# A CIN and tower kernel on eight cores: W1's loads moved behind the first fields, the fold add moved to GpSimd, pair products spread, the last tile summed on VectorE

## The chip, the cores and the metric

One Trainium2 chip; the same program runs on its eight cores, each on its own 128 of the 1024 rows, with no traffic between cores. The time is the device time of the slowest core, in microseconds (us). A core has TensorE (PE, matrix products into PSUM), VectorE (DVE), ScalarE (ACT), GpSimd (POOL) and SyncE (SP, which here only issues transfers). Each engine runs its own list of instructions in order and waits on semaphores.

## The reference, cut to what matters

32 table lookups give every row a field matrix x0 of 32 fields by 32 dims. Two layers follow, then a small tower:

```
z1[b, h, m, d] = x0[b, h, d] * x0[b, m, d]
cur1[b, n, d]  = relu(sum over h, m of z1 * filter_0[h, m, n])        # 32*32 products -> 128 units
z2[b, h, m, d] = x0[b, h, d] * cur1[b, m, d]
cur2[b, n, d]  = relu(sum over h, m of z2 * filter_1[h, m, n])        # 32*128 products -> 128 units
z = concat(sum over d of cur1, sum over d of cur2)                    # 256 numbers a row
y = relu(relu([z, dense] @ W_top1 + b1) @ W_top2 + b2) @ W_top3
```

Everything is float32.

## The kernel before

**Tiles.** A core's 128 rows are eight slabs of 16 rows; 16 rows by 32 dims are 512 columns (`COLS`). A slab is four tiles of 128 columns. In layer 2 a tile takes eight *steps*, and a step handles four of the 32 fields h: so 32 steps a slab and 256 in all. "s" below is the step in its slab (0 to 31), "k" that in its tile (0 to 7).

**Layer 2, one step.** PE multiplies a tile of cur1 by 512 columns of W1 (`layer2`, L970 to L972). The float32 product is made of three products of a high and a low part: `w1_hi` with `cur1_hi`, `w1_lo` with `cur1_hi`, `w1_hi` with `cur1_lo`. The result stands in one of six PSUM banks (`MIX_BANKS`); step s + 6 can't begin before step s has been taken out. Taking it out means scaling by x0. The role strings say who does it: "A" is ScalarE (`multiply`, L624, four activations into a slot of `prod`), "D" is VectorE (`multiply_add`, L800, four multiply-adds onto slot 0). A tile "ADADADAD" has its last D at k = 7, "ADADAADA" at k = 6 and five A's instead of four.

**Summing a tile.** When a tile's D's are done, GpSimd issues a transfer that adds two slots onto two others (`add_slots`, L542). Then it finishes the tile before (`add_rest`): a 128x512 add (L551), for a tile with five A's one more (L555), and two folds (L528, L533). VectorE adds the result to the slab's sum (`add_tile`, at k = 3 of a later tile). Tile 30 is summed by GpSimd alone (`add_product`, L517, L521). Tile 31, the last, is shared: one add on GpSimd (`LAST_ADDS`, L517), the rest by matmuls with the identity on PE (`sum_last_tile`, L1031), the folds on VectorE (`fold_last`, L830, L833), and PE adds these too (L1034). The last `sum_layer2` (L982) and the tower follow.

**Layer 1.** For slabs 0 and 1 x0 is turned over and multiplied on VectorE (L738), transposed on PE (L921) and copied out. From slab 2 on SP writes the gathered fields to DRAM and reads them back as `window` and `base`, and VectorE multiplies these into `pairs` (`multiply_pairs`, L749: four products of 128x512, and for slabs 2, 4 and 6 a last one, L755, which serves two slabs). PE then multiplies `pairs` by the folded filter `w0` (`layer1`, L949), between layer 2's steps.

**The order.** Nothing is scheduled at run time. `LEAD` says how many steps ahead of its slab each piece of layer 1 is put into an engine's list: `"pairs": [50, 46, 42, 38, 34]` puts the products of slab n at s = 14, 18, 22, 26 and 30 of the second slab before it, or of the one before. `due(step, work)` yields what belongs behind a step.

**The front.** SP loads the ids, piece 0 of W1 (512 KB, two steps' columns each of four pieces), the folds of filter 0 (512 KB) and their tails. GpSimd gathers slab 0 in two halves of two gathers. Each half is turned (L720, L738) on VectorE, transposed on PE, copied out, and multiplied by `w0` (L931). VectorE makes `w0` by adding the folds (L847, L848). ScalarE rounds W1 into `w1_hi` (`round_w1`, L604) and VectorE makes `w1_lo` (`low_w1`, L701); the lists `W1_HIGH` and `W1_LOW` say how many of the eight are done before which half. PE runs 48 transposes of the identity before its first real work (`WARM_UP`, L987).

## Time and profile before

Three runs: 250.8, 250.85 and 251.56 us, median 250.85. The profiled execution took 250.88 us; its slowest core, core 3, spans 248.7 us from its first to its last instruction, so 2.18 us lie around the span.

| core 3, span 248.7 us | busy us | share | instructions |
|---|---|---|---|
| PE (matmul) | 235.8 | 95% | 1020 |
| VectorE | 188.5 | 76% | 591 |
| ScalarE | 176.6 | 71% | 607 |
| GpSimd | 164.3 | 66% | 177 |
| L749, pair products, 24 of 128x512 | 27.7 | mean 1.154 | 24 |
| L551, GpSimd adds of 128x512 | 47.9 | mean 1.595 | 30 |

Busy PE is not PE at its peak: a matmul's end is modelled, and records overlap. What counts is the distance from one start to the next. An instruction that waits for a lock or a port is counted as busy while it waits, so a group whose mean is far above its shortest record is worth a look. "Idle before" an instruction names what released it.

### The profile page before, as it was taken

The numbers are of one execution on the slowest core, as the hardware profiler recorded it, in microseconds if no ns is written. First come the engines' busy times: TensorE is split into PE (matmuls) and PEld (weight loads), VectorE is DVE, ScalarE is ACT, GpSimd is POOL, SyncE is SP. The second block draws the span as 40 slices with busy tenths as digits, with TensorE's granted clock in tenths as the row PEclk, the third lists the DMA queues.
The fourth block names the chain that finished last, engine by engine and source line by source line (L and its number), as shares of the span: only waits on it lengthen the run. The fifth ranks groups of instructions, "written<-read, shape, count | busy, mean of one in ns | idle before, by whom it ended". The sixth has DMA issues, their size and how long they took to land.

```text
span 248.7 us, 3885 instructions; the slowest of 8 cores (245.0 to 248.7 us)
## 1 busy us (share of the span) xinstructions
PE 235.8 (95%) x1020; PEld 180.8 (73%) x1020; DVE 188.5 (76%) x591; ACT 176.6 (71%) x607; POOL 164.3 (66%) x177
## 2 busy tenths in 40 slices
PE   7798899999997999899997999899998999999996
PEld 7676775777775778676765778676886778888875
DVE  0489984898599767996699758996699639698921
ACT  2369773967897669966886569966896589986701
POOL 5337265689939986669959974777638562968830
PEclk9999999999999999999999999999999999999998
DMA  3690197569494458894594558964425431655000
GB/s 84 183 227 10 35 189 193 105 146 281 96 256 89 90 108 155 225 284 93 92 272 85 93 105 170 245 116 86 87 42 107 93 71 30 124 106 109 0 3 0
DMA packets 13672, 30.36 MB, mean 122 GB/s; under 512 B 2273, under 2 KB 4354, under 8 KB 13650
## 3 DMA queue, kind: packets, MB, share of 16 engines
q0 software_dynamic: 5344, 16.26, 35.8%
q1 hardware_dynamic: 8306, 13.86, 19.7%
q8 instruction: 8, 0.13, 0.2%
q14 instruction: 14, 0.11, 0.1%
HBM read 13.59 MB, written 0.79 MB: 58 GB/s over the span
## 4 chain that ended last, share of the span: by engine, by line
PE 52%; DVE 21%; issue 10%; ACT 7%; POOL 5%; DMA 4%; POOLq 1%; DVEq 0%
DVE prod L800 15%; PE mix L970 12%; PE mix L972 11%; PE mix L971 11%; PE layer_ps L949 8%; ACT prod L624 6%; DVE pairs L749 2%; DMA land<-in_table,idx 2%; DMA prod<-prod 2%; PE layer_ps L941 2%; PE mix L1012 1%; POOL part L551 1%; PE layer_ps L931 1%; DVE cur_lo L775 1%; PE layer_ps L921 1%
## 5 line engine op out<-in xcount | busy, mean ns | idle before, releaser
L624 ACT ACTIVATE prod<-mix,x 128x128 f32<-128x128 f32 x420 | 116.9, 384 | 33.8 <-PE mix L972 32.7
L970 PE MATMUL mix<-w_hi,cur_hi 128*128 128x512 f32 x256 | 113.6, 444 | 5.9 <-DVE prod L800 5.5
L800 DVE SCALAR_TENSOR_TENSOR prod<-mix,x,prod 128x128 f32<-128x128 f32 x348 | 95.9, 341 | 30.0 <-PE mix L972 15.8
L971 PE MATMUL mix<-w_lo,cur_hi 128*128 128x512 f32 x256 | 100.2, 392 | 0.0
L972 PE MATMUL mix<-w_hi,cur_lo 128*128 128x512 f32 x256 | 100.2, 392 | 0.0
L970 PEld LDWEIGHTS mix<-w_hi,cur_hi 128*128 128x128 f32 x256 | 48.1, 188 | 26.3 <-DVE prod L800 11.4
L971 PEld LDWEIGHTS mix<-w_lo,cur_hi 128*128 128x128 f32 x256 | 48.2, 188 | 15.1 <-issue 6.7
L542 POOL DMA_DIRECT2D prod<-prod x30 | 27.9, 930 | 46.1 <-DVE prod L800 38.6
L972 PEld LDWEIGHTS mix<-w_hi,cur_lo 128*128 128x128 f32 x256 | 48.0, 188 | 10.5
L551 POOL TENSOR_TENSOR part<-prod 128x512 f32<-128x512 f32 x30 | 47.9, 1595 | 3.8 <-DMA prod<-prod 3.8
L624 ACT ACTIVATE prod<-mix,x_twice 128x128 f32<-128x128 f32 x140 | 38.9, 394 | 9.7 <-PE mix L972 9.0
L501 POOL DMA_INDIRECT land<-in_table,idx x32 | 33.8, 1056 | 13.6 <-DVE turning L738 5.7
L800 DVE SCALAR_TENSOR_TENSOR prod<-mix,x_twice,prod 128x128 f32<-128x128 f32 x116 | 31.9, 341 | 9.1 <-PE mix L972 5.1
L749 DVE TENSOR_TENSOR pairs<-window,base 128x512 f32<-128x512 f32 x24 | 27.7, 1154 | 0.0
L528 POOL TENSOR_TENSOR folded<-part 128x256 f32<-128x256 f32 x31 | 24.3, 784 | 4.4
L949 PE MATMUL layer_ps<-pairs,w 128*128 128x512 f32 x48 | 24.5, 590 | 0.0
L555 POOL TENSOR_TENSOR part<-part,prod 128x512 f32<-128x512 f32 x13 | 18.0, 1387 | 1.9
L533 POOL TENSOR_TENSOR cur<-folded 128x128 f32<-128x128 f32 x31 | 16.4, 529 | 2.4
L949 PEld LDWEIGHTS layer_ps<-pairs,w 128*128 128x128 f32 x48 | 9.0, 188 | 2.1
L604 ACT ACTIVATE w_hi<-prod 128x512 fp32r<-128x512 f32 x8 | 4.6, 622 | 6.4 <-DMA prod<-in_w 6.4
L987 PE MATMUL sums_ps<-ident 128*128 128x128 f32 x48 | 7.6, 335 | 1.5 <-POOL ident L571 1.5
L987 PEld LDWEIGHTS sums_ps<-ident 128*128 128x128 f32 x48 | 7.4, 178 | 1.5 <-POOL ident L571 1.5
(79 smaller groups left out, 126.0 us busy)
## 6 DMA issues: line engine op xcount, KB each, us to landing
prod<-prod POOLq DMA_DIRECT2D x30, 512.0 KB, 4.9
window<-fields_scratch SPq DMA_DIRECT2D x24, 256.0 KB, 5.9
prod<-in_w SPq DMA_DIRECT2D x4, 512.0 KB, 5.5
base<-fields_scratch SPq DMA_DIRECT2D x6, 256.0 KB, 3.7
top<-in_top SPq DMA_DIRECT2D x2, 512.0 KB, 8.1
fields_scratch<-land SPq DMA_DIRECT2D x12, 64.0 KB
base_last<-fields_scratch SPq DMA_DIRECT2D x9, 64.0 KB, 3.9
window_last<-fields_scratch SPq DMA_DIRECT2D x9, 64.0 KB, 3.3
```

The lines of the kernel that those rows point to most:

```text
L501: nc.gpsimd.indirect_dma_start(out=land[:, g, :], out_offset=None, in_=table, in_offset=bass.IndirectOffsetOnAxis(ap=idx[:, g:g + 1].bitca ...
L528: nc.gpsimd.tensor_tensor(folded[:], part[:, tile % 2, 0:2 * UNITS], part[:, tile % 2, 2 * UNITS:], ALU.add).then_inc(folds_done, 1)
L542: nc.gpsimd.dma_start(slots[:, 0:half], slots[:, half:], accum_op=ALU.add).then_inc(slots_added[tile % 2], 16)
L551: nc.gpsimd.tensor_tensor(total, mine[0], mine[1], ALU.add).then_inc(sums_done, 1)
L555: nc.gpsimd.tensor_tensor(total, total, more, ALU.add).then_inc(sums_done, 1)
L624: op = nc.scalar.activation(prod[:, tile % PROD_TILES, i, cols], mix[(n * STEPS + s) % MIX_BANKS][:, cols], ACT.Copy, scale=scale_of(n, j, h))
L749: nc.vector.tensor_tensor(by_tile(pairs[:, n % 2, i, :]), by_row(window[:, n % 2, i, :]), by_row(base[:, n % 2, :]), ALU.mult).then_inc(pa ...
L800: nc.vector.scalar_tensor_tensor(so_far, mix[(n * STEPS + s) % MIX_BANKS][:, cols], scale_of(n, j, h), so_far, ALU.mult, ALU.add).then_inc ...
L949: nc.tensor.matmul(layer1_ps[:], filter0(t), pairs[:, n % 2, t, :], start=(t == 0), stop=False)
L970: nc.tensor.matmul(bank[:], hi, w1_hi[:, cols], start=True, stop=False)
L971: nc.tensor.matmul(bank[:], hi, w1_lo[:, cols], start=False, stop=False)
L972: nc.tensor.matmul(bank[:], lo, w1_hi[:, cols], start=False, stop=True).then_inc(mix_done, 1)
```

## The change

Five edits.

1. **Loads of W1.** Piece 0 is issued after half 0's gathers have landed, the other three after half 1's. The rounding and the low parts follow later too: `W1_HIGH` becomes `[0, 2, 6]`, and the last two chunks of ScalarE come behind steps 0 and 2 (`W1_HIGH_AT`), those of VectorE behind step 1 (`W1_LOW_AT`). `WARM_UP` goes from 48 to 38.
2. **The folds.** GpSimd adds them, behind its fourth gather, and VectorE keeps only the tails' add.
3. **Roles of slab 0.** Its tile 0 becomes "ADADAADA": one D less, one A more.
4. **Pairs.** From slab 4 on, every six steps: s = 4, 10, 16, 22 and 28. Slab 3 keeps its old places.
5. **The last tile.** VectorE makes both adds of the four slots that GpSimd and PE shared; PE sums slot 0 alone, and begins the tower's third chunk before it waits for the folds.

```diff
-FIRST_ROLES = ["ADADADAD"] * 3 + ["ADADAADA"]
+FIRST_ROLES = ["ADADAADA", "ADADADAD", "ADADADAD", "ADADAADA"]
-LAST_ADDS = 1
 LEAD = {
-    "pairs": [50, 46, 42, 38, 34], "last high": [31], "last low": [29],
+    "pairs": [60, 54, 48, 42, 36], "last high": [29], "last low": [26],
...
+    EARLY + 1: LEAD | {"pairs": [50, 46, 42, 38], "multiply": [], "copy": [], "transpose": []},
-WARM_UP = 48
+WARM_UP = 38
-W1_HIGH = [2, 4, 6]
-W1_LOW = [2, 4]
+W1_HIGH = [0, 2, 6]
+W1_HIGH_AT = {0: 6, 2: 7}
+W1_LOW = [2, 4, 6]
+W1_LOW_AT = {1: [6, 7]}
 # SP
-            read_w1(0)
             sp.dma_start(folds[:], folds_in).then_inc(fold_loaded, 16)
             sp.dma_start(tails[:], tails_in).then_inc(fold_loaded, 16)
             sp.wait_ge(gathered_half[0], 16 * HALF_GATHERS)
-            read_w1(1)
+            read_w1(0)
             sp.wait_ge(gathered_half[1], 16 * HALF_GATHERS)
-            for i in range(2, W1_PIECES):
+            for i in range(1, W1_PIECES):
                 read_w1(i)
 # GpSimd
             for g in range(SLAB_GATHERS):
                 gather(g)
+            pool.wait_ge(fold_loaded, 16 * 2)
+            nc.gpsimd.tensor_tensor(w0[:, 0:FULL, :], folds[:, 0, :, :], folds[:, 1, :, :], ALU.add).then_inc(w0_ready, 1)
...
-                for i in range(LAST_ADDS):
-                    add_product(LAST_TILE, i)
 # VectorE, fold_last
-                dve.wait_ge(sums_done, sums_before(LAST_TILE) + LAST_ADDS)
+                mine = [prod[:, LAST_TILE % PROD_TILES, a, :] for a in range(len(a_steps(LAST_TILE)))]
+                dve.wait_ge(folds_done, 2 * (LAST_TILE - 2) + 1)
+                dve.wait_ge(prods_done, prods_before(ALL_TILES))
+                for i, more in enumerate(mine[2:]):
+                    if i > 0:
+                        dve.wait_ge(last_added, i)
+                    nc.vector.tensor_tensor(added, mine[1] if i == 0 else added, more, ALU.add).then_inc(last_added, 1)
+                dve.wait_ge(last_added, len(mine) - 2)
                 dve.wait_ge(folds_done, 2 * LAST_TILE)
...
 # PE, sum_last_tile
-                for i in slots:
...
+                for u in range(GROUP):
+                    pe.wait_ge(macs_done, macs_before(ALL_TILES) - GROUP + u + 1)
+                    nc.tensor.matmul(total, ident[:], prod[:, LAST_TILE % PROD_TILES, 0, u * UNITS:(u + 1) * UNITS],
+                                     start=(u == 0), stop=False)
+                begin_mlp1(range(begun[1], begun[2]))
                 pe.wait_ge(last_folded, 2)
```

VectorE's list in a slab without a last product (during slab 3, the products of slab 5), before. The first row is the turn of x0 behind s = 3, "prod<-mix" x4 is one D step, and "pairs" are the products.

```order
L729 STREAM_TRANSPOSE x<-land 128x128
L761 TENSOR_TENSOR pairs_last<-pairs,pairs_last 32x512
L800 SCALAR_TENSOR_TENSOR prod<-mix,x,prod 128x128 x8
L781 TENSOR_REDUCE sum<-cur 128x16
L800 SCALAR_TENSOR_TENSOR prod<-mix,x,prod 128x128 x8
L823 SCALAR_TENSOR_TENSOR sums_ps<-cur,sums_ps 128x128
L800 SCALAR_TENSOR_TENSOR prod<-mix,x,prod 128x128 x4
L749 TENSOR_TENSOR pairs<-window,base 128x16x4x8
L800 SCALAR_TENSOR_TENSOR prod<-mix,x,prod 128x128 x4
L749 TENSOR_TENSOR pairs<-window,base 128x16x4x8
```

The same place now:

```order
L731 STREAM_TRANSPOSE x<-land 128x128
L751 TENSOR_TENSOR pairs<-window,base 128x16x4x8
L802 SCALAR_TENSOR_TENSOR prod<-mix,x,prod 128x128 x4
L763 TENSOR_TENSOR pairs_last<-pairs,pairs_last 32x512
L802 SCALAR_TENSOR_TENSOR prod<-mix,x,prod 128x128 x4
L783 TENSOR_REDUCE sum<-cur 128x16
L802 SCALAR_TENSOR_TENSOR prod<-mix,x,prod 128x128 x4
L751 TENSOR_TENSOR pairs<-window,base 128x16x4x8
L802 SCALAR_TENSOR_TENSOR prod<-mix,x,prod 128x128 x4
L825 SCALAR_TENSOR_TENSOR sums_ps<-cur,sums_ps 128x128
```

The first two products now stand behind s = 3 and s = 9, where the first two stood behind s = 14 and s = 17.

VectorE's list in the front, from the turning of half 0 on, before ("w<-folds" is the fold add, "w_lo" a low part of W1):

```order
L738 TENSOR_TENSOR turning<-x_twice 128x2x16
L847 TENSOR_TENSOR w<-folds 128x512
L848 TENSOR_TENSOR w_tail<-tails 16x128
L742 COPY pairs<-mix 128x256 x2
L720 STREAM_TRANSPOSE x_twice<-land 128x2x32 x2
```

and now:

```order
L740 TENSOR_TENSOR turning<-x_twice 128x2x16
L856 TENSOR_TENSOR w_tail<-tails 16x128
L744 COPY pairs<-mix 128x256 x2
L722 STREAM_TRANSPOSE x_twice<-land 128x2x32 x2
L740 TENSOR_TENSOR turning<-x_twice 128x2x128 x4
```

The 128x512 add is gone from this list; nothing else moved here. Further on, where layer 2 begins, VectorE's list was

```order
L767 SCALAR_TENSOR_TENSOR cur_lo<-sums_ps,cur_hi 128x256
L701 TENSOR_TENSOR w_lo<-prod,w_hi 128x512 x4
L800 SCALAR_TENSOR_TENSOR prod<-mix,x_twice,prod 128x128 x8
L872 TENSOR_TENSOR w<-last_folds 128x256
L720 STREAM_TRANSPOSE x_twice<-land 128x4x32 x2
L738 TENSOR_TENSOR turning<-x_twice 128x4x128
```

and is now

```order
L769 SCALAR_TENSOR_TENSOR cur_lo<-sums_ps,cur_hi 128x256
L703 TENSOR_TENSOR w_lo<-prod,w_hi 128x512 x2
L802 SCALAR_TENSOR_TENSOR prod<-mix,x_twice,prod 128x128 x4
L703 TENSOR_TENSOR w_lo<-prod,w_hi 128x512 x2
L802 SCALAR_TENSOR_TENSOR prod<-mix,x_twice,prod 128x128 x4
L882 TENSOR_TENSOR w<-last_folds 128x256
```

Two of the four low parts moved behind the D of step 1; ahead of slab 1's turning stands the same work in another order.

## Rows read from the trace of the kernel before

**Rows 1.** Profile page, part 4: the chain that ended last, by engine.
```profile
PE 52%; DVE 21%; issue 10%; ACT 7%; POOL 5%; DMA 4%; POOLq 1%; DVEq 0%
```

**Rows 2.** Waits of PE: waiting line, what ended it; us, times, longest.
```profile
PE mix L970 <- DVE prod L800: 5.5, 6, 1.4
```

**Rows 3.** Timeline of PE: start, us, instruction, count, [idle before <- releaser].
```profile
25.60 0.44 PE L921 MATMUL layer_ps<-ident,turning 128*128 128x128 f32 x2 [1.47 <-DVE turning L738]
...
78.30 0.50 PE L970 MATMUL mix<-w_hi,cur_hi 128*128 128x512 f32 x1 [1.41 <-DVE prod L800]
...
105.38 0.50 PE L970 MATMUL mix<-w_hi,cur_hi 128*128 128x512 f32 x1 [0.89 <-DVE prod L800]
...
187.79 0.50 PE L970 MATMUL mix<-w_hi,cur_hi 128*128 128x512 f32 x1 [0.81 <-DVE prod L800]
```

**Rows 4.** Chain in order of time, 107 to 113 us: start, us, what.
```profile
107.04 0.23 PE mix L970
...
109.08 0.86 PE layer_ps L949 x2
```

**Rows 5.** Timeline of VectorE and GpSimd, 99 to 107 us.
```profile
99.79 2.15 DVE L800 SCALAR_TENSOR_TENSOR prod<-mix,x,prod 128x128 f32<-128x128 f32 x8
...
101.86 2.43 DVE L749 TENSOR_TENSOR pairs<-window,base 128x512 f32<-128x512 f32 x1
...
102.12 1.62 POOL L551 TENSOR_TENSOR part<-prod 128x512 f32<-128x512 f32 x1
...
103.88 1.54 POOL L555 TENSOR_TENSOR part<-part,prod 128x512 f32<-128x512 f32 x1
```

**Rows 6.** Line L749, all 24: duration ns least/median/most.
```profile
L749 DVE TENSOR_TENSOR pairs<-window,base x24: 674/682/2433, 42.3 to 184.4; 128x512 f32<-128x512 f32 x24
```

**Rows 7.** Timeline of the front, all engines.
```profile
4.65 1.00 POOL L501 DMA_INDIRECT land<-in_table,idx  x1 [0.27 <-issue]
...
9.39 1.28 SPq L434 DMA_DIRECT2D prod<-in_w  x3
9.40 0.37 DVE L720 STREAM_TRANSPOSE x_twice<-land 128x64 f32<-128x64 f32 x2 [9.40 <-DMA land<-in_table,idx]
9.80 1.53 DVE L738 TENSOR_TENSOR turning<-x_twice 128x256 f32<-128x256 f32 x5
...
11.25 0.68 DVE L847 TENSOR_TENSOR w<-folds 128x512 f32<-128x512 f32 x1
...
11.86 0.27 DVE L848 TENSOR_TENSOR w_tail<-tails 16x128 f32<-16x128 f32 x1
```

**Rows 8.** Tile land, first 26 us: a gather's issue to its landing.
```profile
DMA to landing us min/median/max: 2.4/3.1/6.9
```

**Rows 9.** Timeline of SP and VectorE in slab 3: slab 5's windows, x0's turn.
```profile
98.10 2.49 SPq L456 DMA_DIRECT2D window<-fields_scratch  x4
...
109.57 0.29 DVE L729 STREAM_TRANSPOSE x<-land 128x128 f32<-128x128 f32 x1
```

**Rows 10.** Tile window, all 24 loads: issue to landing.
```profile
DMA to landing us min/median/max: 4.0/5.9/6.9
```

**Rows 11.** Timeline of the tail, all engines.
```profile
236.41 0.28 DVE L823 SCALAR_TENSOR_TENSOR sums_ps<-cur,sums_ps 128x128 f32<-128x128 f32 x1
...
236.77 0.46 POOL L533 TENSOR_TENSOR cur<-folded 128x128 f32<-128x128 f32 x1
...
238.49 0.42 DVE L830 TENSOR_TENSOR folded<-part 128x256 f32<-128x256 f32 x1 [1.80 <-POOL part L517]
...
240.34 0.40 PE L982 MATMUL sums_ps<-small,acc 128*128 128x16 f32 x2
```

**Rows 12.** Spans and mean granted clock of the cores.
```profile
core 0: 246.3 us, clock 1.000
...
core 3: 248.7 us, clock 0.993
```

**Rows 13.** Core 1, stretch 11.20 to 14.60: busy PE, PEld, DVE, ACT, POOL; clock; DMA.
```profile
11.20:14.60 3.40, 3.40 (x11) 2.60 (x11) 3.37 (x12) 1.63 (x4) 1.15 (x1) 0.50 1.20 318
```

More of the change, by code:

```diff
@@ L355, in build_program @@
         folds_done = sem("folds_done")
+        last_added = sem("last_added")
         last_folded = sem("last_folded")
@@ L666, in _ @@
             finish_first(HALVES - 1)
-            for k in range(W1_HIGH[HALVES], TILE_STEPS):
-                round_w1(k)
             for n in range(SLABS):
@@ L672, in _ @@
                         multiply(n, s)
+                    if n * STEPS + s in W1_HIGH_AT:
+                        round_w1(W1_HIGH_AT[s])
                     if n * STEPS + s == W0_HIGH_AT:
@@ L846, in _ @@
             dve.wait_ge(fold_loaded, 16 * 2)
-            nc.vector.tensor_tensor(w0[:, 0:FULL, :], folds[:, 0, :, :], folds[:, 1, :, :], ALU.add).then_inc(w0_ready, 1)
             nc.vector.tensor_tensor(w0_tail[:], tails[:, 0, :], tails[:, 1, :], ALU.add).then_inc(w0_ready, 1)
@@ L857, in _ @@
             split_first(1)
-            for k in range(W1_LOW[1], TILE_STEPS):
+            for k in range(W1_LOW[1], W1_LOW[2]):
                 low_w1(k)
@@ L865, in _ @@
                         multiply_add(n, s)
+                    for late in W1_LOW_AT.get(n * STEPS + s, []):
+                        low_w1(late)
                     if k == ADD_AT and tile >= ADD_LAG:
@@ L1021, in sum_last_tile @@
             def sum_last_tile():
-                products, total = len(a_steps(LAST_TILE)), layer1_ps[:, 0:UNITS]
-                slots = [*range(LAST_ADDS + 2, products), 0]
-                for i in slots:
-                    if i > 0:
-                        pe.wait_ge(prods_done, prods_before(LAST_TILE) + i + 1)
-                    for u in range(GROUP):
-                        if i == 0:
-                            pe.wait_ge(macs_done, macs_before(ALL_TILES) - GROUP + u + 1)
-                        nc.tensor.matmul(total, ident[:], prod[:, LAST_TILE % PROD_TILES, i, u * UNITS:(u + 1) * UNITS],
-                                         start=(i == slots[0] and u == 0), stop=False)
+                total = layer1_ps[:, 0:UNITS]
+                for u in range(GROUP):
[3 more added lines that the diff above has]
+                begin_mlp1(range(begun[1], begun[2]))
                 pe.wait_ge(last_folded, 2)
@@ L1043, in _ @@
             sum_last_tile()
-            begin_mlp1(range(begun[1], begun[2]))
             sum_layer2(GROUPS - 1)
```

## The prediction

> **What bounds the kernel now.** I read the page first, then PE's waits, PE's timeline at those waits, and VectorE and GpSimd just before them.
>
> By the chain that ended last PE holds 52% of the span and VectorE 21% [rows 1]. So PE sets the pace, and the question is where VectorE holds it up. PE's waits name one large item: layer 2's first matmul waits for VectorE's products six times, 5.5 us in all, 1.4 at most [rows 2]. The timeline puts the big ones at 78.30, 105.38 and 187.79 us [rows 3], each at the second step of a slab. Two more like the latter two lie at 133.86 and 160.83 and are within the 5.5. When nothing waits, PE starts a matmul every 0.23 us [rows 4], so a step is 0.69.
>
> Why VectorE is late there is seen just before. A pair product needs 0.68 us, but the longest took 2.43 [rows 6]. The one at 101.86 lasted until 104.29; GpSimd's add L551 ran from 102.12 to 103.74 [rows 5]. The product ended 0.55 after that add, so it got nowhere while the add ran. It stood behind s = 26, right after a tile's last D, which is what sets GpSimd's next adds going. The following D began at 104.22 instead of 102.5, and 1.2 us later PE stood at 105.38.
>
> The Trainium skill ("SBUF — State Buffer", section "Who interferes with whom") says that a VectorE instruction with two inputs in SBUF and a GpSimd instruction that reads SBUF exclude each other, and that the first to issue holds the port for its whole length. The exclusion agrees with the 2.43; that the first wins doesn't, by these records: the product started 0.26 ahead and lost.
>
> At the front PE waits 1.47 us at 25.60 for VectorE's turning of slab 1 [rows 3]. At the end VectorE waits 1.80 us for GpSimd's add of the last tile [rows 11].
>
> **Pairs every six steps.** Nothing is added: as many products, earlier. What decides is the slack around them. Six banks let VectorE be some steps late before PE feels it: six steps are 4.1 us, less about 0.9 for a step's own matmuls. Between s = 6 and s = 17 PE also does layer 1, four times 0.86 us [rows 4], so there steps come slowly; from s = 17 to s = 32 they come at 0.69, 16 steps in 11.0 us.
>
> In this fast stretch VectorE has seven D's (eight are 2.15 us for two steps, so 1.07 each [rows 5]): 7.5 us, and some 1.2 of small things, an estimate that is the same in both. Before, three products of 0.60 and a collision of 1.75 (2.43 less 0.68) came on top: 12.3 us against 11.0, plus a fourth in every second slab. That is a debt of 1.3 to 1.9 us, which with the slack already in use by s = 17 comes out as waits of 0.8 to 1.4 idle. Now one product is left there, s = 22, and in every second slab that of s = 28: 9.3 to 9.9 us, and with a collision at s = 28 up to 11.7. The first is below 11.0, the last is above it by less than the banks' slack.
>
> The collision itself doesn't go. Step 10 stands to tile 0's last D as step 26 stood to tile 2's, so I expect about 2.4 us there. If the second GpSimd add (1.54, [rows 5]) goes first as well, it is 3.9. But from s = 10 to s = 17 PE needs seven steps and three layer-1 products, 4.8 + 2.6 = 7.4 us, and VectorE has only three D's. So it is paid from idle time.
>
> The gain: slab 3 keeps its old places, so the wait at 78.30 stays (1.41 of the 5.5). The other five are 4.1 idle. Records of matmuls last about 0.39 while starts lie 0.23 apart, so each idle hides another 0.16: 4.1 + 5 x 0.16 = 4.9 us. Bounds: 0, if PE finds the debt elsewhere in the slab, and 5.4, with small waits that don't show as idle. I take 4.9, since seven D's and one product fit on rows alone.
>
> Do the data come in time? Slab 5's products now stand behind x0's turn, which was at 109.57 [rows 9]. Without the wait at 105.38 (0.89 + 0.16) it is at 108.5, so the product wants its windows at about 108.8. The loads are issued from 98.10 to 100.6 [rows 9] and land within 6.9 us [rows 10], by 107.5. A front that gets faster moves both. The margin is 1.3 us, and s = 4 is ahead of the slow stretch, so being a little late is free.
>
> **The front.** Half 0's second gather is issued at 4.65 and VectorE starts at 9.40 when it has landed [rows 7], 4.75 later; the least is 2.4, the median 3.1 [rows 8]. Ahead of it in the queues stand 512 KB of W1 and 512 KB of folds. With W1 gone I expect the landing at 4.65 + 2.4 to 3.1 = 7.1 to 7.8, so 1.6 to 2.3 earlier.
>
> From 9.40 to the end of the tails' add VectorE needed 2.73 us (11.86 + 0.27 less 9.40). The fold add leaves, 0.61 from start to start [rows 7]. It comes back in another way: GpSimd does it after its fourth gather, at 4.65 + 3 x 1.27 = 8.4 (1.00 for a gather and 0.27 idle [rows 7]), and that is in the middle of the five turning products (1.53), which have two SBUF inputs. The nearest row for the add is L551, 1.62 [rows 5]. So VectorE is held up 1.3 to 1.6: 2.73 - 0.61 + 1.5 = 3.6, which ends at 10.7 to 11.4 instead of 12.13, 0.7 to 1.4 earlier. By the skill's page the exclusion holds for any such pair, whoever wins; without it the front would gain 2 and more.
>
> Then W1. Its pieces 1 to 3 are issued as before, at about 9.4 [rows 7], but now with piece 0 ahead, so they land up to one piece later; the rounding behind steps 0 and 2 and the low parts behind step 1 are there for that. Ahead of slab 1's turning VectorE has the same instructions in another order (four low parts, two D's), so the wait at 25.60 moves and doesn't shrink. Bounds for the front: +1.5, and -1 if W1's last piece holds VectorE up by more than was won. I take 1.0, the middle of 0.7 to 1.4.
>
> The A more in tile 0 costs GpSimd one add (about 1.5 us) and delays gathers of slab 3 by it; that lies beside slack in slab 1, and I take 0.
>
> The shorter warm-up removes 10 transposes that PE did while it waited, so 0 by itself.
>
> **The tail.** VectorE's last D step and the add behind it end at 236.69 [rows 11]. Two adds of 0.68 [rows 6] end at 238.1; if the first has to wait for GpSimd's L533 (until 237.23), at 238.6. The folds began at 238.49. So -0.1 to +0.4. The tower's two matmuls that stood between the folds' sum and L982 at 240.34 now come ahead, 0.2. I take 0.3 together.
>
> **The sum.** 4.9 + 1.0 + 0.3 = 6.2 us. The profiled execution took 250.88 (median 250.85): 244.7.
>
> **The rivals.**
>
> *The debt only moves.* VectorE's total is unchanged, the collision recurs at s = 10, and each slab keeps about half its wait, at another step. For: 2.43 is in the nature of the place. Against: the seven D's and one product above. 250.88 - 2.5 - 1.0 - 0.3 = 247.1.
>
> *The front turns into a loss.* W1's last piece comes a piece later, VectorE waits for it with D's queued behind, and GpSimd's add still holds up the turning: -1.0 instead of +1.0, 246.7. For: W1 now competes with nothing less than before. Against: the pieces behind the first are issued at the same time.
>
> *Slower.* The windows come too late. VectorE would stand at s = 4 with D's queued behind it and PE waiting for their banks. Slab 5 and slab 7 have the tightest margin; after 1.3 us of margin and some 3 us of banks each further us is lost, twice. To eat up 6.2 us each load must be 4.3 + 3.1 = 7.4 us late: 251.3 at 7.7. For: SP's queue has six loads of the last rows ahead of the windows. Against: they landed before the need, and their gathers move with it.
>
> *A core with two clock losses.* Core 3 spans 2.4 us more than core 0 at a lower mean clock [rows 12]; core 1 ran at 0.50, the level of 1.2 GHz, from 11.2 to 14.6 [rows 13], after PE had stood idle behind the warm-up. With fields that come earlier but a turning that is held up, and a tail with fewer matmuls, more cores may lose it at both ends: 1.5 more, 246.2. The Trainium skill ("TensorE: Matmul & The Clock Gate", Part 1) says that idleness brings the slow level back, which these rows bear out.
>
> **Chances.** Forecast, 243.5 to 245.6: 0.55. Debt moves: 0.17. Front a loss: 0.10. Two clock losses: 0.10. Slower: 0.05. Nothing comes of it, about 250: 0.03. A measurement here can tell 0.3%, 0.75 us, from no change. Faster 0.92, same 0.03, slower 0.05. The range 243.0 to 247.7 takes in the forecast and most of the next three, and leaves out about 0.17.
>
> **What would show it.** PE's waits for VectorE's products should fall from 5.5 us to about 1.5, one of them at the second step of slab 2. The pair products' longest should still be above 2 us, now behind s = 10. x0's first turn should start at 7.1 to 7.8, and one of the turning products last over 1 us beside GpSimd's add. Layer 2 should begin about 1 us earlier. VectorE's fold of the last tile should start within 0.5 us of its old distance from its last D. I am wrong if PE waits at s = 1 of slabs 3 to 6 as before, or if a product behind s = 4 waits for its windows.

## The result: 1.0% faster, where 2.5% was forecast

The changed kernel takes 248.41 us (median of eight runs, 246.92 to 249.25); the kernel before, run beside it, 250.66. The ratio is 0.9898, 95% interval 0.9878 to 0.9919. The forecast was 244.7 with a range of 243.0 to 247.7: right in the direction, 3.7 us too low. The profiled execution took 247.98 us, 1.8 of it around the span of the slowest core, core 5. Executions in which the cores of one die were granted a lower clock throughout, and which took 6 to 12% longer, are left out of every median and ratio here.

Spans and mean granted clock of two cores, after (rows 12 are those of before):

```profile
core 0: 244.0 us, clock 1.000
...
core 5: 246.2 us, clock 0.986
```

**The middle did more than forecast.** PE's waits in core 5, after: waiting line, what ended it; us, times, longest (rows 2 before; three lines of the front, the same within 0.1 before and after, are left out).

```profile
...
PE mix L980 <- DVE prod L802: 1.4, 1, 1.4
PE mix L980 <- issue: 1.3, 1, 1.3
...
PE layer_ps L1040 <- DVE cur L842: 0.9, 1, 0.9
PE mix L980 <- DVE w_lo L703: 0.6, 1, 0.6
PE layer_ps L931 <- ACT pairs L640: 0.4, 1, 0.4
PE sums_ps L992 <- DVE acc L825: 0.4, 1, 0.4
```

Of six waits for VectorE's products (5.5 us) one is left, 1.4, the one at s = 1 of slab 2. From the start of step 96 to that of step 255 PE now needs 124.77 us in seven cores (124.81 in core 0), against 130.83 in core 3 before (129.43 to 130.89 in its other cores): 6.06 less in the slowest cores, where 4.9 was forecast. The collision itself is still there. Line L751, all 24 pair products (rows 6 before), duration ns least/median/most, and the idle time ahead of them:

```profile
L751 DVE TENSOR_TENSOR pairs<-window,base x24: 651/802/2446, 45.1 to 178.1; 128x512 f32<-128x512 f32 x24
...
  DMA window<-fields_scratch: 0.9, 2
```

The longest, 2446 ns, is one that was not moved: slab 3's product in its old place, behind s = 26 of slab 1. The wait that is left comes behind it:

```profile
76.48 2.45 DVE L751 TENSOR_TENSOR pairs<-window,base 128x512 f32<-128x512 f32 x1
...
80.02 0.50 PE L980 MATMUL mix<-w_hi,cur_hi 128*128 128x512 f32 x1 [1.41 <-DVE prod L802]
```

Of the products that were moved, the longest takes 1.8 to 3.0 us, by core, in seven cores the one behind s = 10, and PE feels none of it. Two products wait 0.9 us in all for their windows: the first of slab 2 (0.70) and the first of slab 7, behind s = 4 of slab 5 (0.18 here, up to 1.26 in other cores). PE feels none of that either.

**The front gave nothing, and PE waits in new places.** Timeline of the front, core 5, after (rows 7 before): start, us, engine, line, [idle before <- releaser].

```profile
7.33 5.45 SPq L437 DMA_DIRECT2D prod<-in_w  x4
7.33 0.37 DVE L722 STREAM_TRANSPOSE x_twice<-land 128x64 f32<-128x64 f32 x2 [7.33 <-DMA land<-in_table,idx]
7.74 3.12 DVE L740 TENSOR_TENSOR turning<-x_twice 128x256 f32<-128x256 f32 x5
8.18 1.28 POOL L581 TENSOR_TENSOR w<-folds 128x512 f32<-128x512 f32 x1
...
16.36 1.15 ACT L606 ACTIVATE w_hi<-prod 128x512 fp32r<-128x512 f32 x2 [0.89 <-DMA prod<-in_w]
...
17.40 0.50 PE L980 MATMUL mix<-w_hi,cur_hi 128*128 128x512 f32 x1
...
18.93 1.16 ACT L606 ACTIVATE w_hi<-prod 128x512 fp32r<-128x512 f32 x2 [1.42 <-DMA prod<-in_w]
...
21.74 0.50 PE L980 MATMUL mix<-w_hi,cur_hi 128*128 128x512 f32 x1 [1.33 <-issue]
...
23.98 0.50 PE L980 MATMUL mix<-w_hi,cur_hi 128*128 128x512 f32 x1 [0.57 <-DVE w_lo L703]
```

Half 0 is turned at 7.33 instead of 9.40 (in four cores at 7.1 to 7.6, in the other four only at 8.4 to 8.6, against 8.8 to 9.8 before), and layer 2 begins at 17.40. But ScalarE waits twice for W1 (0.89 and 1.42), and PE stands at step 4 (21.74) and step 6 (23.98). From step 0 to step 96 the eight cores need 85.8 to 88.5 us, against 84.9 to 85.3 before.

**The tail became longer, not shorter.** The end of core 5, after (rows 11 before; L544 issues the last accumulating transfer, L553 is the first add that needs it):

```profile
221.52 0.88 POOL L544 DMA_DIRECT2D prod<-prod  x1 [0.22 <-POOL cur L535]
...
226.67 1.29 POOL L553 TENSOR_TENSOR part<-prod 128x512 f32<-128x512 f32 x1 [1.51 <-DMA prod<-prod]
...
232.22 1.17 DVE L836 TENSOR_TENSOR part<-prod 128x512 f32<-128x512 f32 x1
...
234.28 0.42 DVE L839 TENSOR_TENSOR folded<-part 128x256 f32<-128x256 f32 x1
...
235.09 0.49 PE L1040 MATMUL layer_ps<-cur,ident 128*128 128x128 f32 x2 [0.95 <-DVE cur L842]
...
235.96 0.49 PE L992 MATMUL sums_ps<-small,acc 128*128 128x16 f32 x2 [0.38 <-DVE acc L825]
```

PE stands 0.95 and 0.38 us there. Before, it stood once, for half as long:

```profile
PE layer_ps L1034 <- DVE cur L833: 0.5, 1, 0.5
```

Then the clock goes. Windows of the same core: us, PE busy (x) PEld busy (x) DVE busy (x) ACT busy (x) POOL busy (x), PEclk, DMA share, GB/s.

```profile
235.00:236.00 1.00, 0.53 (x3) 0.34 (x3) 0.52 (x3) 0.00 (x0) 0.00 (x0) 1.00 0.00 0
236.00:237.00 1.00, 1.00 (x5) 0.78 (x5) 0.00 (x0) 0.28 (x1) 0.00 (x0) 0.56 0.00 0
237.00:238.00 1.00, 1.00 (x4) 0.78 (x4) 0.00 (x0) 0.00 (x0) 0.00 (x0) 0.50 0.00 0
```

The granted clock drops to 0.50, the level of 1.2 GHz, after those gaps. In the tail of the profiled executions that happened in one core of eight before and in six of eight after. From step 255's start to the end core 5 needs 16.1 us, against 14.2 in core 3 before (with a fall) and 12.7 to 12.8 in its other cores (without).

For the slowest cores, before and after: start of step 96 from 103.65 to 105.33 (+1.7), steps 96 to 255 -6.06, the rest +1.8. That is -2.5, the difference of the spans.

### The profile page after: what moved, and what is told of

Its sections match the earlier page's. It is cut to its first block, busy times and chain, and to the rows that moved or that the text cites. A ratio compares the mean times of both kernels' runs of the same rounds, so it can differ in the third digit from the quotient of the medians.

```text
span 246.2 us, 3851 instructions; the slowest of 8 cores (242.5 to 246.2 us)
## 1 busy us (share of the span) xinstructions
PE 234.7 (95%) x1002; PEld 181.1 (74%) x1002; DVE 190.0 (77%) x588; ACT 176.3 (72%) x611; POOL 166.6 (68%) x178
## 4 chain that ended last, share of the span: by engine, by line
PE 79%; DVE 8%; issue 6%; DMA 3%; ACT 2%; SPq 0%
PE mix L980 22%; PE mix L981 21%; PE mix L982 21%; PE layer_ps L959 8%; DVE prod L802 4%; DMA prod<-in_w 2%; PE layer_ps L951 2%; PE mix L1022 1%; DVE w_lo L703 1%; ACT prod L626 1%; PE mix L1060 1%; DVE pairs L751 1%; PE layer_ps L931 1%; DVE part L836 1%; DMA ids_sb<-in_ids_t 1%
## 5 line engine op out<-in xcount | busy, mean ns | idle before, releaser
L544 POOL DMA_DIRECT2D prod<-prod x30 | 28.1, 936 | 39.3 <-DVE prod L802 33.1
L553 POOL TENSOR_TENSOR part<-prod 128x512 f32<-128x512 f32 x30 | 48.1, 1603 | 3.7 <-DMA prod<-prod 3.7
L626 ACT ACTIVATE prod<-mix,x_twice 128x128 f32<-128x128 f32 x144 | 40.0, 400 | 9.7 <-PE mix L982 9.2
L503 POOL DMA_INDIRECT land<-in_table,idx x32 | 34.6, 1080 | 13.1 <-DVE turning L740 3.4
L802 DVE SCALAR_TENSOR_TENSOR prod<-mix,x_twice,prod 128x128 f32<-128x128 f32 x112 | 31.1, 341 | 9.9 <-PE mix L982 5.5
L530 POOL TENSOR_TENSOR folded<-part 128x256 f32<-128x256 f32 x31 | 25.2, 814 | 4.4
L751 DVE TENSOR_TENSOR pairs<-window,base 128x512 f32<-128x512 f32 x24 | 26.3, 1097 | 0.9 <-DMA window<-fields_scratch 0.9
L557 POOL TENSOR_TENSOR part<-part,prod 128x512 f32<-128x512 f32 x14 | 19.7, 1404 | 2.0
L535 POOL TENSOR_TENSOR cur<-folded 128x128 f32<-128x128 f32 x31 | 14.9, 482 | 2.4
L640 ACT ACTIVATE pairs<-mix 128x256 f32<-128x256 f32 (+1 forms) x6 | 2.2, 384 | 8.7 <-PE mix L931 8.5
```

Of the source, the lines that this page charges most:

```text
L503: nc.gpsimd.indirect_dma_start(out=land[:, g, :], out_offset=None, in_=table, in_offset=bass.IndirectOffsetOnAxis(ap=idx[:, g:g + 1].bitca ...
L530: nc.gpsimd.tensor_tensor(folded[:], part[:, tile % 2, 0:2 * UNITS], part[:, tile % 2, 2 * UNITS:], ALU.add).then_inc(folds_done, 1)
L544: nc.gpsimd.dma_start(slots[:, 0:half], slots[:, half:], accum_op=ALU.add).then_inc(slots_added[tile % 2], 16)
L553: nc.gpsimd.tensor_tensor(total, mine[0], mine[1], ALU.add).then_inc(sums_done, 1)
L557: nc.gpsimd.tensor_tensor(total, total, more, ALU.add).then_inc(sums_done, 1)
L626: op = nc.scalar.activation(prod[:, tile % PROD_TILES, i, cols], mix[(n * STEPS + s) % MIX_BANKS][:, cols], ACT.Copy, scale=scale_of(n, j, h))
```

## The experiments

My theory after the traces: the pairs are worth 5 to 6 us, the late pieces of W1 and a tail that lets the clock fall give half of it back. The rivals stand with each run. The ratio of each is to the kernel before, run beside it on the same chip.

### The pairs alone

```diff
 # the kernel before, with
-    "pairs": [50, 46, 42, 38, 34], "last high": [31], "last low": [29],
+    "pairs": [60, 54, 48, 42, 36], "last high": [29], "last low": [26],
+    EARLY + 1: LEAD | {"pairs": [50, 46, 42, 38], ...},
```

> The kernel before with one of the edits alone: the new places of the pairs (and of the last chunk's split, and slab 3's own list). Theory A (the pairs took about 6 us out of the middle, and the front and the tail of the changed kernel each gave something back): the front and the tail stay as before, so the time is near 250.7 - 6.1 = 244.6 us, 0.975 of before, well under the changed kernel's 248.4. From step 255's start to the end of the span 12.7 us in most cores, steps 96 to 255 in about 124.8 us. Rival B (whatever lies ahead, the clock falls in the tail when TensorE comes to it without stalls in the middle, so the gain of the middle is paid back there): 247 us or more, with TensorE at clock 0.5 in the tail of most cores.

Measured: 245.77 us, 0.9799 (0.9773 to 0.9825), 2.0% or some 5 us faster, and so 1.0% better than all five edits together. Steps 96 to 255 take 124.77 us in every core, steps 0 to 96 84.9. Two of PE's waits in core 3:

```profile
PE mix L978 <- DVE prod L806: 1.4, 1, 1.4
PE layer_ps L1042 <- DVE cur L839: 0.5, 1, 0.5
```

Theory A, though its 244.6 was 1.2 too low. In cores whose clock held, the median span went from 246.0 to 240.3 us, but the slowest core's mean clock was under 0.990 in five of the six executions, where the kernel before came that low in one of 29. So 6.1 us of the middle came out as 5. In the profiled execution, the slowest of the six, five of the eight tails had a fall of the clock (1.5 us each).

### The old loads of W1; the old tail

```diff
 # front_old: the changed kernel, with
-FIRST_ROLES = ["ADADAADA", "ADADADAD", "ADADADAD", "ADADAADA"]
+FIRST_ROLES = ["ADADADAD"] * 3 + ["ADADAADA"]
-WARM_UP = 38
+WARM_UP = 48
 # and W1's loads, W1_HIGH and W1_LOW as before
 # tail_old: the changed kernel, with fold_last, sum_last_tile and
 # GpSimd's add_product(LAST_TILE, 0) as before
```

> The changed kernel with the edit of W1's loads undone: W1's pieces are issued as before, with the old places of their rounding, the old first list of roles and 48 warm-up transposes; GpSimd still adds the folds, the pairs and the last tile are as changed. Theory A (the late pieces of W1 starve steps 4 and 6): the waits at steps 4 and 6 go, step 96 starts 1 to 2 us earlier in the slowest core; the tail stays slow, so about 248.4 - 1.5 = 246.9 us, 0.984 of before. Rival B (the front loses because GpSimd's add of the folds slows VectorE's products for half 0): the waits go no further than to another place, step 96 starts where it does in the changed kernel, and the time is within 0.3% of 248.4.

> The changed kernel with the last tile's edit undone: GpSimd makes the one addition, TensorE sums the last slot and slot 0 with 16 instructions, and the third chunk of the first MLP layer is begun behind the sum. Theory A (TensorE's 0.95 us without work ahead of the last sum is what the clock falls after, and a stretch at 1.2 GHz costs 1.4 to 2.8 us): from step 255's start to the end 12.7 us in nearly all cores, no stretch at 0.5 in the tail of most; the slowest core gives about 246.2 us, 0.982 of before. Rival B (the tail is slow for the additions' own time on VectorE and the clock falls anyway, since the middle now runs without stalls): clock 0.5 still in the tail of five or six cores, about 0.4 us gained, 248.0 us.

Measured: the old loads 245.80 us, 0.9807 (0.9779 to 0.9836), 1.1 us better than theory A; the old tail 247.29, 0.9865 (0.9832 to 0.9897), nearer to its rival B, with a fall in three of the eight profiled tails. With the old loads (and the old roles) the waits at steps 4 and 6 are gone and steps 0 to 96 take 84.9 to 85.3 us. But the tail surprised me. I measure it here from step 255's start to ScalarE's last activation, in cores where the clock held. Before, and in the run of the pairs alone, it is 10.9 us. The changed tail code takes 10.4 with the old front and 10.9 to 11.1 with the new one; the old tail code takes 11.5 with the new front. So VectorE's adds do save 0.45 us, and something in the front's edits costs the tail 0.5 to 0.6, 200 us later. Neither theory had that.

The trace points at a cause. GpSimd's add L553 of the tile before last waits for its accumulating transfer, 512 KB. With the new front, from that transfer's issue to the add 5.15 us pass (221.52 to 226.67 above). In the kernel before it was 4.6; there, core 3's add reads:

```profile
230.51 1.28 POOL L551 TENSOR_TENSOR part<-prod 128x512 f32<-128x512 f32 x1 [1.01 <-DMA prod<-prod]
```

1.51 against 1.01 of waiting. In that stretch there is one packet that isn't the transfer's own. The queues of core 5, after, 224.0 to 226.4 us (packets, MB, share of 16 engines):

```profile
q14 instruction: 1, 0.01, 0.8%
```

One load of 8 KB of instructions, 5.2 us ahead of step 255, among the transfer's last packets. The packets' own times agree: of the transfer's packets of 4096 bytes, one that starts 0.3 us after the load's end takes 532 ns, where most take some 333, and the one that starts behind it ends last, 3.77 us ahead of step 255. All others have ended 4.3 us ahead of it, as all do in the kernel before. In the kernels with a fast tail it comes 7.4 to 7.7 us ahead, as the transfer begins. VectorE has four multiply-adds fewer in slab 0 with the new roles, so its loads may come later. That was the new theory, and the runs on the roles test it.

### TensorE kept busy in the tail

```diff
 # tail_warm: the changed kernel, with
                 begin_mlp1(range(begun[1], begun[2]))
+                fill(4)     # matmuls ident x ident into the bank of the fourth chunk
                 pe.wait_ge(last_folded, 2)
...
             sum_last_tile()
+            fill(1)
             sum_layer2(GROUPS - 1)
```

> The changed kernel with 4 more matmuls of the identity (into the bank that the fourth chunk of the first MLP layer takes next) where TensorE waits for the folded tile, and 1 more where it waits for the last addition to the sum; their results are overwritten. Nothing else differs, and VectorE keeps its additions. Theory A (the fall of the clock comes from the gap in TensorE's work): no stretch at 0.5 in the tail of most cores, 13.1 us from step 255's start to the end, about 246.5 us, 0.983 of before. Rival B (the additions' own time or their collisions with GpSimd make the tail slow): nothing gained, 248.4 us, with the clock as it was or the added matmuls in the way by up to 0.3 us.

Measured: 245.18 us, 0.9801 (0.9776 to 0.9825): 1.0% better than the changed kernel, by five matmuls that compute nothing (theory A had 246.5). Timeline of PE, core 0 (L1036 is the fill, x8 and x2 its records):

```profile
232.91 1.16 PE L1036 MATMUL mix<-ident 128*128 128x128 f32 x8
234.10 0.49 PE L1048 MATMUL layer_ps<-cur,ident 128*128 128x128 f32 x2
234.43 0.39 PE L1036 MATMUL mix<-ident 128*128 128x128 f32 x2
234.97 0.40 PE L992 MATMUL sums_ps<-small,acc 128*128 128x16 f32 x2 [0.16 <-DVE acc L825]
```

No core's clock fell in the tail, and the tail of an undisturbed core is no shorter than in the changed kernel (10.9 to 11.1 us). So the gain is the clock's alone, theory A. All executions say the same: 5 of 40 cores have a mean clock under 0.997, against 46 of 64 in the changed kernel, and the median span of the others is 241.9 against 242.0 us.

### The roles

```diff
 # roles_old: the changed kernel, with
-FIRST_ROLES = ["ADADAADA", "ADADADAD", "ADADADAD", "ADADAADA"]
+FIRST_ROLES = ["ADADADAD"] * 3 + ["ADADAADA"]
 # roles_only: the kernel before, with the opposite change
 # pad_dve: the changed kernel, with, on VectorE in slab 0,
+                    if n * STEPS + s == 12:
+                        for i in range(6):
+                            nc.vector.memset(pad[:, i:i + 1], 0.0)
```

> The changed kernel with its first list of roles alone put back (tile 0 has four products of ScalarE and four of VectorE again, not five and three). Theory A: with the roles as changed VectorE runs through four instructions fewer, which moves the 8 KB load of instructions on DMA queue 14 from 7.7 us ahead of step 255 into the last accumulating transfer of GpSimd, whose slowest part then lands some 0.6 us late; with the old roles the load moves out again, GpSimd's last tile but one is folded 7.3 us behind its step as in the kernel before, and the tail takes 12.2 us where the clock doesn't fall; about 247.5 us, 0.987 of before. Rival B: GpSimd is late in the tail because of the late pieces of W1 and their splits themselves, whatever the roles; the tail keeps its 13.1 us, and since ScalarE's order in slab 0 was made for the new roles the waits at steps 4 and 6 are as long or longer: 248.4 us or more.

> The changed kernel with 6 one-column memsets of an unused tile added to VectorE in slab 0 (step 12), nothing else. Theory A: what the changed roles cost is that VectorE has a step less, so that its 8 KB load of instructions comes 2.5 us later and falls into GpSimd's last accumulating transfer; six instructions more move the load back by about as much, ahead of that transfer's last packets, the transfer's end goes from 3.75 to 4.35 us ahead of step 255, and the tail and the time are those with the old roles: 12.2 us where the clock doesn't fall, about 245.4 us, 0.979 of before. Rival B: the roles cost by themselves (a fifth product of ScalarE in tile 0 and what GpSimd adds for it): nothing changes, 248.4 us, 0.990.

> The kernel before with the new first list of roles alone. Theory A (the load of instructions moves into GpSimd's last accumulating transfer here too): that transfer's end goes from 4.35 to 3.75 us ahead of step 255, GpSimd's fold of the last tile but one from 7.3 to 7.9 us behind its step, and the tail from 12.7 to 13.3 us, with falls of the clock in more of the cores: 251.3 to 252.5 us, 1.002 to 1.007 of before. Rival B (the roles cost by themselves or only together with the late pieces of W1): the tail stays at 12.7 us, 250.7 us, with at most a few tenths in slab 0.

Measured: roles put back 245.02 us, 0.9789 (0.9754 to 0.9824), better than the changed kernel by 1.1%, some 2.7 us, and than theory A by 2.5. The six memsets 247.03, 0.9849 (0.9818 to 0.9880), half-way between theory A and rival B. The new roles alone in the kernel before 253.18, 1.0119 (1.0085 to 1.0152): 1.2% or some 3 us slower, more than theory A had.

GpSimd's issue and add with the roles put back, core 2, and PE's sum of the last tile:

```profile
221.19 0.88 POOL L544 DMA_DIRECT2D prod<-prod  x1 [0.23 <-POOL cur L535]
...
225.76 1.29 POOL L553 TENSOR_TENSOR part<-prod 128x512 f32<-128x512 f32 x1 [0.95 <-DMA prod<-prod]
...
234.27 0.49 PE L1040 MATMUL layer_ps<-cur,ident 128*128 128x128 f32 x2 [0.47 <-DVE cur L842]
```

4.57 us from issue to add, and PE's gap is 0.47 instead of 0.95. The load of instructions is now found ahead, between 221.2 and 223.6 us:

```profile
q14 instruction: 1, 0.01, 0.9%
```

With the six memsets, core 2, the same two rows of GpSimd:

```profile
222.63 0.88 POOL L545 DMA_DIRECT2D prod<-prod  x1 [0.22 <-POOL cur L536]
...
227.20 1.30 POOL L554 TENSOR_TENSOR part<-prod 128x512 f32<-128x512 f32 x1 [0.93 <-DMA prod<-prod]
```

4.57 again, with the new roles in place. Six instructions without a purpose, 200 us earlier, move the load from 5.2 to 7.4 to 7.7 us ahead of step 255 in all eight cores and bring the transfer's end from 3.7 to 3.8 back to 4.3 to 4.4 ahead. That is theory A: the transfer ends late where the load falls among its last packets, and only there. That the load and the late packets share one of the 16 DMA engines is not on record. In the kernel before with the new roles (core 4) the delay appears, and with it PE's gap:

```profile
231.20 1.30 POOL L551 TENSOR_TENSOR part<-prod 128x512 f32<-128x512 f32 x1 [1.60 <-DMA prod<-prod]
...
239.99 0.49 PE L1034 MATMUL layer_ps<-cur,ident 128*128 128x128 f32 x2 [1.13 <-DVE cur L833]
```

Rival B has a part too, earlier in the same core:

```profile
29.39 0.63 PE L921 MATMUL layer_ps<-ident,turning 128*128 128x128 f32 x4 [0.39 <-ACT pairs L638]
```

The fifth product of ScalarE stands ahead of its copy of slab 1's pairs, and PE waits 0.39 us for that copy at step 12, 0.58 from start to start. It waits so in the changed kernel too, and with the memsets; not with the roles put back. So the roles cost 0.6 us in slab 0, 0.5 to 0.6 by the load, and the falls that PE's longer gap brings. The memsets took away the second only, and about half of the loss with it; five of the eight cores in their profiled run still lost the clock in the tail. What the other half holds beside the 0.6 us is not shown: over all executions 27 of 40 cores have a mean clock under 0.997 with the memsets and 22 of 48 with the roles put back, with the same gaps in the tail.

The Trainium skill ("Runtime: NRT & Kernel Launch", section "Instruction fetch mechanics") says that each engine fetches its instructions by DMA block by block while it executes, and that crossing a block's end costs little, "mostly hidden". No row here shows an engine waiting for such a load; but a transfer on the path that sets the end came 0.6 us later where such a load fell among its packets.

### The add of the folds

```diff
 # fold_dve: the changed kernel, with
-            pool.wait_ge(fold_loaded, 16 * 2)
-            nc.gpsimd.tensor_tensor(w0[:, 0:FULL, :], folds[:, 0, :, :], folds[:, 1, :, :], ALU.add)...
+            nc.vector.tensor_tensor(w0[:, 0:FULL, :], folds[:, 0, :, :], folds[:, 1, :, :], ALU.add)...
```

> The changed kernel with the add of the folds given back to VectorE behind half 0's products, where the kernel before has it; W1's loads stay late. Theory A (the front loses by W1's landing): 0.68 us more on VectorE ahead of its copies of half 0, the waits at steps 4 and 6 stay, step 0 to step 96 takes 85.8 to 88.5 us as in the changed kernel; the time within 0.5 us of 248.4. Rival B (GpSimd's add beside the products for half 0, which took 3.1 us there against 1.5 us for the same rows before, is what the front loses by): step 0 starts 1 us earlier in all cores and about 1 us is gained, 247.4 us.

Measured: 247.88 us, 0.9893 (0.9865 to 0.9921), which can't be told from the changed kernel's 0.9898. VectorE's front, core 2:

```profile
8.05 1.53 DVE L738 TENSOR_TENSOR turning<-x_twice 128x256 f32<-128x256 f32 x5
9.51 0.68 DVE L854 TENSOR_TENSOR w<-folds 128x512 f32<-128x512 f32 x1
```

The products take 1.53 again instead of 3.12, so GpSimd's add is a loss: 1.6 us of waiting to save 0.61. Layer 2 begins 0.5 us earlier in the median core (16.9 against 17.4 us). Steps 0 to 96 then take 85.9 to 88.1 us, and step 96 starts at 104.5 us in the median core, against 104.3: the waits at steps 4 and 6 take what the start won. Theory A for the time; of B the earlier start is half true.

### Slab 3 too, and the versions put together

```diff
 # pairs_slab3: the pairs alone, and
-    EARLY + 1: LEAD | {"pairs": [50, 46, 42, 38], ...},
+    EARLY + 1: LEAD | {"pairs": [48, 42, 36, 30], ...},
 # best1: that list, W1's loads and the roles as before, WARM_UP = 62,
 #        the new tail with fill(1) and fill(1); best2: fill(2) and fill(2)
 # best_late: that list, late W1, the old roles, WARM_UP = 38, fill(2) and fill(1)
```

> The kernel with the pairs' edit alone, and slab 3's pairs spread by six steps too (48, 42, 36 and 30 steps ahead). Theory A (the wait at step 65 is the slow pair at step 26 of slab 1, in the same way as in the other slabs): the wait of 1.57 us at step 65 goes, steps 32 to 96 take 52.6 us instead of 54.2, and the time falls by a further 1.5 us, from 245.5 to about 244.0 us, 0.974 of before. Rival B (slab 3's windows land at 60.6 to 62.9 us, 1 to 3 us ahead of step 48's start, so VectorE waits for them in front of its products in some cores): the wait moves to steps 49 to 55, and nothing or under 0.5 us is gained.

> What the runs so far point to, put together: pairs every six steps in all slabs, slab 3 included; W1's loads and splits and the first roles as in the kernel before; GpSimd adds the folds; 62 warm-up transposes instead of 48, so that TensorE doesn't stand 2 us in front of half 0 in the cores whose warm-up ends early; VectorE adds the last tile, with one more matmul of the identity in each of TensorE's two waits there. If the clock falls come from those gaps: no stretch at 0.5 in any core but one or two, a tail of 12.2 us in all cores, steps 0 to 96 in 83.4 us, and about 241.5 us, 0.963 of before. If the clock falls in the front or the tail all the same: 243.5 us, 0.971.

> The changed kernel with the old first roles, slab 3's pairs spread too, and 2 and 1 matmuls of the identity in TensorE's two waits of the tail; W1's loads stay late as changed. Against the version with W1's loads as before (242.4 us, 0.968), this tells what the late loads are worth by themselves. Theory A (they start step 0 at 17.2 us in every core and avoid the early fall of the clock, but cost 0.9 us of displaced splits and up to 1.8 us more at steps 4 and 6): steps 0 to 96 take 84.0 to 86.0 us instead of 83.1, no early falls, 242.5 to 243.5 us, 0.970. Rival B (slab 3's spread gives the late pieces their slack back): 241.0 us or less.

> The version with everything put together once more, with 2 matmuls of the identity instead of 1 in each of TensorE's two waits of the tail, so that no gap is left there. If the falls that remained (one core in eight in the profiled run, with gaps of 0.18 and 0.16 us left) come from those gaps, no core falls in the tail, and the time is that of a run without a fall, 240.9 to 241.3 us, 0.962; the extra matmuls stand in the way by up to 0.25 us. If the falls come whatever the gaps, 242.6 us, 0.969.

| kernel | us | ratio to before | 95% |
|---|---|---|---|
| pairs, slab 3 too | 242.56 | 0.9681 | 0.9657 to 0.9705 |
| old loads, new tail filled, longer warm-up | 242.43 | 0.9680 | 0.9643 to 0.9717 |
| late loads, old roles, new tail filled | 242.17 | 0.9687 | 0.9655 to 0.9720 |
| old loads, tail filled twice as much | 242.20 | 0.9677 | 0.9647 to 0.9707 |

All four beat both kernels, by 3.2% and 2.2%, and can't be told apart. Slab 3's spread gave 1.4 us more than its theory A: the steps gained the 1.8 us of the wait, and no core of 48 came under a mean clock of 0.990, where five did with the pairs alone. The wait at s = 1 of slab 2 is gone, and steps 0 to 96 take 83.1 us with the old loads (85.1 in one core), 83.4 to 84.9 with the late ones. The simplest of them changes one table of numbers. In undisturbed cores the new tail is 0.45 us shorter there too; the time is that of the slowest of eight, and one core with a fall hides it: in the second kernel 5 of 48 cores have a mean clock under 0.997, and in five of its six executions one of them was the slowest. In its profiled execution that core had a gap of 0.16 us only. Core 1, columns as above:

```profile
233.00:234.00 1.00, 1.00 (x7) 1.00 (x6) 0.31 (x1) 0.37 (x1) 0.00 (x0) 0.50 0.00 0
```

I expected 0.962 to 0.963 of two of these and got 0.968: the fill doesn't free the slowest core altogether. Late loads, with the old roles, neither gain nor lose time that can be told here; in cores whose clock held they cost 0.5 us (238.8 against 238.3 in the second kernel).

Over the 14 profiled executions: where PE's first gap in the tail is about 0.5 us, 16 of 48 cores lost the clock there; where it is about 1 us, 20 of 32; where it is filled, 1 of 32.

The mean clock of every core is on record for all executions. A fall of the clock lowers it to about 0.993, two to about 0.986:

| kernel | cores under 0.997 | under 0.990 | median span of the cores above 0.997, us |
|---|---|---|---|
| before | 103 of 232 | 4 | 246.0 |
| changed | 46 of 64 | 25 | 242.0 |
| changed, old tail | 16 of 40 | 4 | 241.9 |
| changed, roles put back | 22 of 48 | 0 | 240.4 |
| before, new roles | 31 of 40 | 14 | 245.8 |

So in cores whose clock held the change was worth some 4 us. The time is that of the slowest core, and in all eight executions of the changed kernel that was a core under 0.990. In the kernel before, the new roles show above all in the falls: the nine cores that held the clock are no slower.

## Why the prediction was wrong, step by step

**The step that failed, and cost most, is one sentence:** "The A more in tile 0 costs GpSimd one add ... I take 0." Alone it costs 1.2% in the kernel before, and 1.1% in the changed one: PE's wait of 0.58 us in slab 0, 0.6 us of GpSimd's last transfer, and the falls of the clock behind PE's longer gap. I looked at what GpSimd has to add and not at ScalarE's list, where the copy for slab 1 stood behind the new product, nor at the length of VectorE's list, which moved a load of instructions. The first could have been read from the order of the instructions; the second from no row shown ahead of the prediction. With that edit taken back the time is 245.02, 0.3 from the forecast, but part of that is luck: the middle gave 1.2 more than its term, and the front some 1.3 less.

**Front, +1.0: the second step that failed.** Its parts came true by half: the first turn lies at 7.1 to 7.6 (forecast 7.1 to 7.8) in four cores only, and the products were held up beside GpSimd's add (3.12 with the add, 1.53 without it). Layer 2 begins 0.6 us earlier (17.4 against 18.0 in the median of the cores whose clock held), not 1.0, and the late loads of W1, with the splits moved behind them, count from there on. The pieces land at 11.2, 16.2, 18.9 and 20.8 us in core 5, against 7.4, 13.4, 15.8 and 18.1 before in core 3, 2.7 to 3.8 later: half 1's gathers are now under way together with piece 0, and pieces 1 to 3 are issued only when they have landed, from 11.5 on. I had taken that issue to stay "at about 9.4". With the roles put back, steps 0 to 96 take 0.7 to 2.8 us more than before. In the median core step 96 starts at 103.2 us before, 104.3 in the changed kernel and 103.5 with the roles put back. That was the rival "the front turns into a loss", half of it.

**Pairs, 4.9: right, and under-sized.** The waits at s = 1 of slabs 3 to 6 are gone, the collision is paid from slack, slab 3's wait stayed: as worked out. It gave 6.06 instead of 4.9, above its own upper bound of 5.4: 0.5 at the steps behind those waits, and 0.9 at s = 25 to 30 of slab 3, of which 0.4 was in the sum. "The debt only moves" is refuted. One reading was off: the wait at 133.86 was 1.38 idle, not like those of 0.8.

**Tail, 0.3: right by itself, 0.45,** but cancelled by GpSimd's delay and then by the clock. The rival "a core with two clock losses" named a cause that the runs bear out (with the old tail code 16 of 40 cores have a mean clock under 0.997, with the new one 46 of 64) and priced it at 1.5; three cores lost 2.7 to 3.0 in the tail. Two rivals came together here, and the chances had priced each alone.

**Windows in time:** the margin of 1.3 us was worked out for slab 5. Slab 5's windows came in time, but in every core slab 7's first product, behind s = 4, waited for its own, by 0.18 to 1.26 us. So the last sign of being wrong did occur; it cost PE nothing: steps 96 to 255 take 124.77 us with waits of 0.18 to 1.00 us, and 124.81 with the one of 1.26. The rival "slower" didn't occur; its price at 7.7 is 251.5 by its own terms (244.7 and twice 3.4), not 251.3.

Still open: in the changed kernel, with the fill and with the memsets, the last store takes 0.3 us longer than in the kernel before (2.09 to 2.16 us from the last activation's start to the end, against 1.81 to 1.87). The time around the span is 1.8 us there, against 2.2, so that little of it shows in the time; the cause is not known. That the load is VectorE's is inferred from the memsets, since the record names a queue only.

## What to carry to other kernels

Spread work that collides into the stretch where its reader has slack: it needs no new instruction, and it was all of the gain that the time shows here. Undo each small edit by itself, above all one that was priced at zero; here one role letter cost half of the gain. Where the time is that of the slowest of eight cores, look at the gaps of TensorE ahead of the last stretch in every core, and fill them before shortening anything else.

## What the hardware showed that I had not expected

A 512 KB accumulating transfer ended 0.6 us later where a load of 8 KB of instructions fell among its last packets, and that load's place in time moved with the count of instructions 200 us earlier: six memsets moved it by 2.2 to 2.5 us. And the clock fell after gaps as short as 0.5 us, in a third of the cores, and once after 0.16 us; so the number of cores that lose it in one execution says little, and only the count over many does.
